# Three turns of row sums placed one tile or one visit later, and the counts of two tiles taken together in the last two rows of sweep 1

### What is the reference?

```python
x = _layernorm(x + _L0_gnn_ref(x, adj, W))          # (dinv * (adj + I) * dinv) @ x @ W, dinv from the row sums
x = _layernorm(x + _L1_gnn_ref(t, x, adj))          # 1 - 0.1 x - 0.01 sum(x * (adj @ x))
x = _layernorm(x + _L2_gnn_ref(x, adj, W_w, W_b))   # relu(((adj + I) @ x) W^T + b), over its norm
x = _layernorm(x + _L3_gnn_ref(x, adj, adj, ...))   # sign sums, two GRU cells, attention by the signs of adj
```

### What does the change do?

The turns of rows 6 and 5 of sweep 2 come after the third tile (index 2) of their visits instead of after the second. The turn of row 0 of sweep 3, which came after the second tile of visit (1,2), comes after the second tile of visit (1,1). In rows 6 and 7 of sweep 1 TensorE makes the product of an even tile and goes on; after the product of the odd tile it counts both, and then makes the kept products that belong to the two tiles. What VectorE and ScalarE do, and in which order, is not touched.

```diff
 TURN_AFTER = {(visit_at(2, 6, 7), 1): (2, 7), 
-              (visit_at(2, 5, 7), 1): (2, 6), (visit_at(2, 4, 7), 1): (2, 5),
+              (visit_at(2, 5, 7), 2): (2, 6), (visit_at(2, 4, 7), 2): (2, 5),
               (visit_at(2, 3, 7), 1): (2, 4)}
 EARLY_CHAINS = {n: key for (n, q), key in TURN_AFTER.items()}
 for key, n in ENDS.items():
-    TURN_AFTER[n + 1, 0 if VISITS[n + 1].kind == "pair" else 1] = key
+    later = 1 if key == (3, 0) else 0
+    TURN_AFTER[n + 1 + later, 0 if VISITS[n + 1].kind == "pair" else 1] = key
...
+def by_two(row):
+    return row >= ROWS - 2
...
# TensorE, sweep 1, behind the product of tile t
-                        pe.wait_ge(act_seen, ACT_NO[t])
-                        counts(count_sums[r % 2], sign_slot(t), k == 0 and q == 0).then_inc(signs_used, 1)
-                        j = k * Q + q - KEPT_FROM
-                        if j == 0 and kept:
-                            pe.wait_ge(x_made[0], r)
-                        if 0 <= j < len(kept):
-                            kept_product(kept[j][0], kept[j][1], r - 1)
-                        if j == 8 and kept:
-                            turn_row_counts(r - 1)
+                        if by_two(r) and q % 2 == 0:
+                            continue
+                        for b in range(t - 1 if by_two(r) else t, t + 1):
+                            pe.wait_ge(act_seen, ACT_NO[b])
+                            counts(count_sums[r % 2], sign_slot(b), b == vis.n * Q and k == 0).then_inc(signs_used, 1)
+                        for b in range(t - 1 if by_two(r) else t, t + 1):
+                            j = b - r * ROWS * Q - KEPT_FROM
+                            if j == 0 and kept:
+                                pe.wait_ge(x_made[0], r)
+                            if 0 <= j < len(kept):
+                                kept_product(kept[j][0], kept[j][1], r - 1)
+                            if j == 8 and kept:
+                                turn_row_counts(r - 1)
```

More of the change, by code:

```diff
@@ L142 @@
 ENDED_BY = {n: key for key, n in ENDS.items()}
-TURN_AFTER = {(visit_at(2, 6, 7), 1): (2, 7), (visit_at(2, 5, 7), 1): (2, 6),
-              (visit_at(2, 4, 7), 1): (2, 5), (visit_at(2, 3, 7), 1): (2, 4)}
+TURN_AFTER = {(visit_at(2, 6, 7), 1): (2, 7), (visit_at(2, 5, 7), 2): (2, 6),
+              (visit_at(2, 4, 7), 2): (2, 5), (visit_at(2, 3, 7), 1): (2, 4)}
 EARLY_CHAINS = {n: key for (n, q), key in TURN_AFTER.items()}
 for key, n in ENDS.items():
-    TURN_AFTER[n + 1, 0 if VISITS[n + 1].kind == "pair" else 1] = key
+    later = 1 if key == (3, 0) else 0
+    TURN_AFTER[n + 1 + later, 0 if VISITS[n + 1].kind == "pair" else 1] = key
 assert [TURN_AFTER[at] for at in sorted(TURN_AFTER)] == CHAINS
@@ L224, in number_tiles @@
                 used_by_pe(t)
[L225 to L228, removed]
+            if v.sweep == 1 and v.row and not (by_two(v.row) and q % 2 == 0):
+                for b in range(t - 1 if by_two(v.row) else t, t + 1):
+                    j = b % row_tiles - KEPT_FROM
+                    if 0 <= j < len(kept_tiles(v.row - 1)):
+                        used_by_pe(kept_tiles(v.row - 1)[j][0])
         if v.n == FIRST_OF[2]:
```

### What did one profiled run look like?

The page is one execution under the profiler, slowest core; times in us unless marked ns, Lnnn a source line. Parts: engine busy times, 40 slices in busy tenths (PEclk is TensorE's granted clock), DMA queues, the critical chain, the costliest instruction groups (busy, mean ns, idle before and its releaser), DMA issues.

```text
span 2542.4 us, 24595 instructions
## 1 busy us (share of the span) xinstructions
PE 2325.8 (91%) x8926; PEld 944.2 (37%) x8926; DVE 1083.2 (43%) x1289; ACT 1578.5 (62%) x1200; POOL 105.2 (4%) x189
## 2 busy tenths in 40 slices
PE   2456787899999999999999999999999999999997
PEld 0112222233344443344444434444444434444443
DVE  7899999899531102221111032211201034345454
ACT  6777777777665573966774704444434466666665
POOL 1000000000100000000000031000000020000000
PEclk9967888899999999999999999999999999999999
DMA  9999999999999899999898789776676587887884
GB/s 400 421 421 421 421 421 413 414 416 421 407 421 376 312 362 371 421 409 368 331 327 314 267 344 384 275 254 233 233 260 234 192 344 307 303 304 292 302 304 149
DMA packets 140688, 862.36 MB, mean 339 GB/s; under 512 B 22432, under 2 KB 22592, under 8 KB 40208
## 3 DMA queue, kind: packets, MB, share of 16 engines
q1 hardware_dynamic: 139792, 859.89, 87.0%
q0 software_dynamic: 768, 0.82, 0.1%
HBM read 858.55 MB, written 2.10 MB: 339 GB/s over the span
## 4 chain that ended last, share of the span: by engine, by line
PE 74%; DMA 14%; DVE 6%; ACT 4%; issue 1%; SPq 0%; DVEq 0%; POOL 0%; ACTq 0%; POOLq 0%
PE odd L698 21%; PE even L698 19%; DMA ring<-in_adj_t 14%; PE even L676 8%; PE mid L676 6%; PE tail L676 5%; DVE ring L1325 5%; PE tail L735 4%; ACT signs L1116 2%; PE mid L948 2%; PE odd L735 2%; PE even L685 1%; PE odd L716 1%; ACT signs L1127 1%; PE mid L728 1%
## 5 line engine op out<-in xcount | busy, mean ns | idle before, releaser
L1116 ACT ACTIVATE signs<-ring 128x2048 fp8e4<-128x2048 f32 x512 | 958.5, 1904 | 362.9 <-PE tail L735 161.8
L1325 DVE TENSOR_TENSOR ring<-ring 128x2048 f32<-128x2048 f32 (+3 forms) x317 | 616.4, 1944 | 57.2 <-DMA ring<-in_adj_t 29.7
L698 PE MATMUL odd<-ring,X 128*128 128x512 f32 x1216 | 526.4, 593 | 0.0
L1127 ACT ACTIVATE signs<-ring 128x2048 f16<-128x2048 f32 x256 | 488.7, 1909 | 19.6 <-issue 1.1
L698 PE MATMUL even<-ring,X 128*128 128x512 f32 x1152 | 498.8, 593 | 0.0
L676 PE MATMUL even<-ring,X 128*64 128x512 f32 x1472 | 352.8, 620 | 0.0
L698 PEld LDWEIGHTS odd<-ring,X 128*128 128x128 f32 x1216 | 230.3, 190 | 286.7 <-issue 284.7
L698 PEld LDWEIGHTS even<-ring,X 128*128 128x128 f32 x1152 | 218.0, 190 | 271.4 <-issue 269.9
L716 PE MATMUL odd<-signs,ones 128*32 128x512 fp8e4 x1024 | 122.0, 473 | 182.0 <-ACT signs L1116 181.8
L1325 DVE TENSOR_TENSOR ring<-odd,ring 64x512 f32<-64x512 f32 (+1 forms) x11 | 7.0, 639 | 500.5 <-PE odd L698 500.4
L676 PE MATMUL mid<-ring,X 128*64 128x512 f32 x896 | 217.4, 619 | 2.3 <-POOL ring L641 1.6
(11 more groups left out here) (188 smaller groups left out, 1214.8 us busy)
## 6 DMA issues: line engine op xcount, KB each, us to landing
ring<-in_adj_t SPq DMA_DIRECT2D x784, 1024.0 KB, 9.1
ring<-in_adj_t SPq DMA_DIRECT2D x64, 512.0 KB, 6.6
x_stage<-in_x SPq DMA_DIRECT2D x8, 256.0 KB, 12.2
out_y<-X SPq DMA_DIRECT2D x7, 256.0 KB, 7.9
out_y<-X SPq DMA_DIRECT2D x2, 128.0 KB, 2.1
x_stage<-in_bhhe POOLq DMA_DIRECT2D x1, 96.0 KB, 6.4
x_stage<-in_bhhn POOLq DMA_DIRECT2D x1, 96.0 KB, 8.0
ring<-in_bihe POOLq DMA_DIRECT2D x1, 64.0 KB, 6.1
```

Source lines behind the costliest of these rows:

```text
L698: last = nc.tensor.matmul(into[:, h * HALF:h * HALF + HALF], X[:, k_tile + kk, :], src[:, kk, h * HALF:h * HALF + HALF], start=first and k ...
L1116: nc.scalar.activation(signs[:, (SIGN_NO[t] - 1) % SIGN_SLOTS, :, :], ring[:, SLOT[t], :, :], ACT.Sign, saturate=False)\
L1127: nc.scalar.activation(scanned[:, n % 2, :, :], ring[:, SLOT[t], :, :], ACT.Relu, scale=-1.0, accum_out=neg_seen[:, n:n + 1]).then_inc(act ...
L1325: return do(*operands, **options)
```

### How fast was the old version?

| what | value |
|---|---|
| median of 3 runs | 2548.2 us |
| profiled execution, its time / span of its records | 2544.17 us / 2542.4 us |
| TensorE matmul (PE) busy | 2325.8 us, 91% |
| VectorE (DVE) / ScalarE (ACT) busy | 1083.2 us, 43% / 1578.5 us, 62% |
| TensorE's granted clock, mean | 0.962 of full speed |
| DMA | 862.36 MB, 339 GB/s in the mean |
| chain that ended last | PE 74%, DMA 14%, DVE 6%, ACT 4% |
| TensorE waiting for signs in counts (L716) | 181.8 us in 103 waits |
| TensorE busy from 544 to 624 us / from 1100 to 1300 us | 79.36 of 80 us / 200.00 of 200 us |

### Faster or slower?

New time over old: 1.0026, so close to no change.

The changed kernel took 2552.53 us, the median of 15 runs (2547.96 to 2557.47), against 2545.8 us of 15 runs of the kernel before beside them (2541.16 to 2549.49). The ratio is 1.0026 with a 95% interval of 1.0019 to 1.0033: slower by 6.6 us (4.8 to 8.4). That is 0.26%, just within 0.3%; the interval reaches from 0.19% to 0.33%, over that edge.

The account below looks back on a forecast made before the run. TensorE was taken to bound the kernel from about 660 us on, the DMA to pace sweep 1 before that. The terms summed as 6.7 + 2.0 - 0.7 = 8.0 us, giving 2556 us, range 2550 to 2562.

Parts of the forecast that it names:

- a new wait of TensorE in sweep 3: Sweep 3, before visit (2,3): VectorE's eviction comes after the later turn and chain, so TensorE waits some 6.7 us.
- a slower clock behind it: Sweep 3, after the new wait: slower clock costs 2 us, against 1.6 us lost after the wait of 2.40 us.
- a gain in sweep 2: Sweep 2, the two turns moved a tile: of 1.3 us waited, the first wait goes, the second stays; 0.7 us gained.
- an edge that the text had called one: Whole kernel: within 0.3% means up to 2555.8 us; chances were faster 0.05, same 0.42, slower 0.53.
- The prediction's case for the other outcome: Sweeps 1 and 3: new wait overlaps others, clock doesn't fall, paired counts end sweep 1 a few microseconds earlier; 2547 us.
- The counts by two: End of sweep 1: same matmuls, fewer changes of kind; TensorE may be earlier but then waits for the DMA; counted 0.

### Why was the prediction right?

The forecast was 8 us slower than the kernel before, 2556 us, made of a new wait of TensorE in sweep 3 (6.7), a slower clock behind it (2.0) and a gain in sweep 2 (0.7). Measured were 6.6 us (4.8 to 8.4) and 2552.5 us, inside the range of 2550 to 2562. Part of the distance in absolute time is the base: the three runs of before that I had gave 2548.2 us, fifteen gave 2545.8. The chances leaned to a loss over 0.3% (0.53); it came out at 0.26%, on the other side of an edge that the text had called one. The main mechanism was right and so was its size. That the total came near has some luck in it: in the traces the part of the run around the moved turn lost 5.5 us against 8.0 forecast, and that is a missing step of 4.0 us, made up for in part by two terms that erred the other way by 1.0 and 0.7.

- **The main cause, as forecast: VectorE's order makes TensorE wait.** The turn, in which TensorE turns the finished sums of row 0 of sweep 3 so that VectorE can run the row's chain, was moved from visit (1,2) into visit (1,1). VectorE still runs that chain before it evicts the bank of (1,2), that is, empties it for the next user, and visit (2,3) needs that bank. The wait of TensorE forecast at 6.7 us measured 6.49 us. With this turn alone moved in the kernel before, the kernel took 6.1 us more (ratio 1.0024) and had the same wait, 6.48 us. With all of the change kept and only the eviction put ahead of the chain, the wait was gone and the ratio was 0.9998 (0.9989 to 1.0007).
- **The clock behind the wait: right in kind, uncertain in size.** The prediction put 2 us, from a shorter wait of the kernel before. The 32 products of (2,3) took 10.01 us instead of 7.04 in the changed kernel, 2.97 us lost, and 8.82 us with the turn alone, 1.78 us lost.
- **A step that was missing: the next wait.** The kernel before waits 2.40 us at the next turn, that of row 1, and runs slow matmuls behind it. The prediction's case for the other outcome had said that the new wait might overlap this one, but the sum left it out. In the changed kernel the wait and the slow matmuls were gone, 4.0 us together: 6.5 + 3.0 - 4.0 = 5.5 us is what the trace lost there. The wait came from VectorE, which had stood 4.51 us for a copy of ScalarE, which was behind with passes over tiles. In the changed kernel TensorE came some 9.5 us later to the sums that are copied, and ScalarE stood ready. There is a second cause, which the prediction didn't see, as the description of the change that stands ahead of it said that ScalarE's order is not touched: the table that places the turns also places the chain's square root on ScalarE, so that 13 instead of 17 passes stood between it and the copy. With the eviction put ahead of the chain TensorE made no new pause, and the wait was still only 0.58 us.
- **The two turns of sweep 2: 0.7 us forecast, nothing measured.** The two turns that move by a tile waited 0.67 us each. The prediction had the first wait fall away and the second stay. The first did fall away, but the second became 1.37 us: the square root of row 6's chain had moved with the turn, behind one more pass of ScalarE, and VectorE stood 0.97 us for it instead of 0.27. These 0.7 us are what the step left out, and as many as the gain that didn't come; no run put that square root back alone. The stretch from the turn of row 7 to that of row 0 took 298.91 us before and 298.87 us after, and 298.86 to 298.91 us in the four other kernels' traces, with the two turns moved or not.
- **The counts by two: nothing forecast, nothing clear of the scatter measured.** TensorE does get faster, 4.13 us for two tiles instead of 4.38, and then waits for the DMA, as forecast. With the counts alone the ratio was 1.0005 (0.9996 to 1.0014). What was not forecast is that the new idling can drop the clock: at the end of sweep 1 it fell to 0.50 in the changed kernel's trace, where visit (4,6), the first of sweep 2, took 9.77 us, and it fell with the counts alone; with the eviction put first, which has the pairs too, it stayed at 1.00. Up to the mark behind that visit these three took 2.63, 0.36 and 1.80 us longer than before, and a kernel without the pairs, with the turn of row 0 alone, took 1.18 us longer: in two of the three TensorE waited for tiles there in any case. What the fall costs in the mean stays open.

The profiled spans, 10.7 us apart, overstate the change: 2.26 us of it lie behind the last turn of sweep 4, where the kernel before has the shortest of six executions (511.32 us, the others 513.06 to 515.05), and nothing there was changed.

### What carries over to other kernels?

Before an operation is moved later on one engine, write down what every other engine does in order behind it: a turn that waited for nothing was free where it stood, and its consumer, VectorE, held an eviction behind it that had been finishing just as TensorE asked for the bank. If an operation must come later, move what shouldn't wait for it ahead of its consumer; one exchange on VectorE gave back the whole loss. Look for every place that reads a table before an entry of it is changed: the table of the turns also placed ScalarE's square roots, and their moves made one wait 0.7 us longer and, with the eviction put first, another 1.82 us shorter. And a wait that you take away or add is not to be summed alone: the next wait on the path may be paced by a third engine, which catches up in the pause.

### What did the runs show of the hardware?

The price of a wait of TensorE depends on more than its length. The same wait at the turn of row 1 of sweep 3, 2.39 to 2.40 us long, was followed by a turn of 2.07 us and 16 products of 4.31 us in the kernel before, by 1.16 and 5.35 us with the counts taken by two alone, and by 1.16 and 3.65 us, nothing lost at all, in a kernel that had filler matmuls at the end of sweep 1 besides, almost 400 us earlier. The last two are from the timeline of TensorE, with the counts alone

```profile
1053.98 1.16 PE L736 MATMUL mid<-ident,ring 128*128 128x128 f32 x8 [2.39 <-DVE ring L1337]
1055.07 5.35 PE L684 MATMUL mid<-ring,X 128*64 128x512 f32 x16
```

and with the filler:

```profile
1059.13 1.16 PE L736 MATMUL mid<-ident,ring 128*128 128x128 f32 x8 [2.39 <-DVE ring L1345]
1060.22 3.65 PE L684 MATMUL mid<-ring,X 128*64 128x512 f32 x16
```

The granted clock there fell to 0.50 in the first two and stayed at 1.00 in the third. The wait of 6.5 us cost 1.8 us of slow clock in one execution and 3.0 us in another. The granted clock was 1.00 or 0.50 in the windows that lie wholly on one side, that is 2.4 or 1.2 GHz, and between only where a window holds both. The Trainium skill has the same two levels on the page "TensorE: Matmul & The Clock Gate", section "What's actually happening", and says that how busy the engine has been recently decides between them. The trace agrees in that the clock fell in the wait of 6.49 us; what decided at the waits of 2.4 us no run here shows.

Taking the counts of two tiles together saved 0.25 us per two tiles of row 7 at full clock, with the same matmuls. The products load weights of 128x64 in f32 and the counts of 128x32 in fp8, and two of four changes between them fall away. The Trainium skill says on the page "TensorEngine Tiling (Array Packing)", section "Key Properties", that a change of the tiling mode drains the engine. The saving fits that, at about 0.13 us a change if all of it is put down to the changes; no run here parts the shape of the weights from their type.
